# Zeros for the slot rows from another queue, and two jobs moved within a step

**Profile.** How to read it: one execution, slowest core, us unless ns; L and a number is a source line. 1 busy time by engine, 2 the same in 40 slices (tenths; PEclk the granted TensorE clock), 3 DMA queues, 4 the chain that set the end, 5 groups by cost and what they waited for, 6 DMA issues and landing times.

```text
span 1499.3 us, 19578 instructions
## 1 busy us (share of the span) xinstructions
PE 1167.6 (78%) x5708; PEld 866.9 (58%) x5708; DVE 1311.4 (87%) x1773; ACT 943.6 (63%) x1454; POOL 934.4 (62%) x724
## 2 busy tenths in 40 slices
PE   3703788778888789879988989799879988988730
PEld 2301456445555467668676767677667766767620
DVE  6208889798987999999999999999999999999746
ACT  1302654535445457888879888887888889769400
POOL 0000478798877666876667767776877777677700
PEclk9855799999999999999999999999999999999865
DMA  9799244556545456766667656666666667567488
GB/s 343 225 221 211 70 142 152 192 190 200 169 155 195 139 167 214 232 201 230 198 221 232 213 201 246 203 207 223 231 202 234 195 218 230 188 234 247 146 275 293
DMA packets 138984, 310.52 MB, mean 207 GB/s; under 512 B 13872, under 2 KB 74944, under 8 KB 138752
## 3 DMA queue, kind: packets, MB, share of 16 engines
q1 hardware_dynamic: 98848, 248.35, 50.4%
q10 hardware_dynamic: 29472, 32.05, 8.6%
q0 software_dynamic: 10560, 28.90, 5.0%
HBM read 243.59 MB, written 65.65 MB: 206 GB/s over the span
## 4 chain that ended last, share of the span: by engine, by line
PE 28%; DVE 21%; issue 17%; POOL 15%; ACT 11%; ACTq 3%; DMA 3%; DVEq 1%; POOLq 0%; SPq 0%
POOL scanbuf L1087 10%; DVE scanbuf L1154 7%; DVE y L1143 6%; PE fh L560 5%; PE fh L649 5%; PE y L690 4%; POOL slot_inputs L1071 3%; ACTq L788 3%; ACT L809 3%; ACT scanbuf L886 3%; PE po L631 2%; PE po L593 2%; PE fh L671 2%; DVE region L1164 2%; PE po L582 1%
## 5 line engine op out<-in xcount | busy, mean ns | idle before, releaser
L1087 POOL TENSOR_TENSOR scanbuf<-scanbuf,spreadbuf 128x1024 f32<-128x1024 f32 x256 | 602.4, 2353 | 286.1 <-DVE y L1143 280.6
L886 ACT ACTIVATE scanbuf<-region,am 128x512 f32<-128x512 f32 x512 | 340.2, 715 | 222.7 <-DVE scanbuf L1154 171.1
L1154 DVE TENSOR_TENSOR_SCAN scanbuf<-scanbuf,state,y 128x512 f32<-128x512 f32 x384 | 468.8, 1261 | 0.0
L1143 DVE TENSOR_TENSOR y<-region,spreadbuf 128x512 f32<-128x512 f32 x512 | 357.1, 741 | 0.0
L690 PE MATMUL y<-ident,scanbuf 128*128 128x128 f32 x2048 | 282.7, 283 | 90.5 <-POOL scanbuf L1087 89.7
L690 PEld LDWEIGHTS y<-ident,scanbuf 128*128 128x128 f32 x2048 | 241.6, 146 | 143.3 <-POOL scanbuf L1087 123.6
L649 PE MATMUL fh<-moebuf,wp 128*128 128x256 f32 x992 | 252.3, 400 | 32.8 <-ACT moebuf L892 30.3
L649 PEld LDWEIGHTS fh<-moebuf,wp 128*128 128x128 f32 x992 | 191.7, 200 | 84.3 <-ACT moebuf L892 40.8
L1093 POOL DMA_INDIRECT expert_outputs<-moebuf,iy x124 | 156.1, 1259 | 24.4 <-issue 18.5
L1077 POOL COPY state<-scanbuf 128x2 f32<-128x2 f32 x192 | 57.2, 298 | 154.8 <-DVE scanbuf L1154 154.1
L1154 DVE TENSOR_TENSOR_SCAN scanbuf<-scanbuf,y 128x512 f32<-128x512 f32 x128 | 148.5, 1200 | 0.3 <-ACT scanbuf L886 0.3
(11 more groups left out here) (135 smaller groups left out, 1454.7 us busy)
## 6 DMA issues: line engine op xcount, KB each, us to landing
spreadbuf<-bc_rows SPq DMA_DIRECT2D x256, 512.0 KB, 4.8
wp<-in_packs SPq DMA_DIRECT2D x62, 514.0 KB, 5.3
slot_inputs<-zero ACTq DMA_DIRECT2D x4, 3983.5 KB, 43.6
moebuf<-slot_inputs SPq DMA_DIRECT2D x62, 257.0 KB, 5.3
wp<-in_packs SPq DMA_DIRECT2D x62, 257.0 KB, 4.9
region<-expert_outputs ACTq DMA_DIRECT2D x24, 512.0 KB, 5.8
partial_sums<-xa SPq DMA_DIRECT2D x16, 512.0 KB, 5.9
xa<-partial_sums SPq DMA_DIRECT2D x16, 512.0 KB, 5.4
```

The lines of the kernel that those rows point to most:

```text
L886: e = sa.activation(dA[q % DAR][:, i, :], delta[:, d, :], ACT.Exp, scale=am[:, at:at + 1])
L1087: gp.tensor_tensor(hC[q % 3], h[q % 3], Cb[k % 2], ALU.mult).then_inc(s_hC, 1)
L1143: dv.tensor_tensor(dBu[i][:, :], du[:, d, :], Bb[k % 2][:, i, :], ALU.mult).then_inc(s_dBu, 1)
L1154: dv.tensor_tensor_scan(h[q % 3][:, i, :], dA[q % DAR][:, i, :], dBu[i][:, :], 0.0 if first else state[:, at:at + 1], ALU.mult, ALU.add).t ...
```

**Timings so far.**

| | before |
|---|---|
| median time | 1504.88 us |
| profiled execution | 1501.14 us |
| its span | 1499.3 us |
| PE busy | 1167.6 us (78%) |
| DVE busy | 1311.4 us (87%) |
| ACT busy | 943.6 us (63%) |
| POOL busy | 934.4 us (62%) |
| zeros, ACTq, 4 transfers | 3983.5 KB each, 43.6 us from issue to landing |

**Reference program.**

```python
xn = (x - mean) / sqrt(var + 1e-5)                       # 2 x 2048 x 256
# branch 1: a selective scan
x_, res = split(xn @ W_in)                               # 512 channels each
u = silu(causal_conv(x_, 4 taps) + conv_b)
delta, Bm, Cm = split(u @ W_x)                           # 64, 16, 16
delta = softplus(delta @ W_dt + b_dt)
# per channel and state n of 16, for each token t in order:
state = exp(delta * A) * state + delta * B_t * u
y_t = sum_n(state * C_t)
branch1 = ((y + u * D) * silu(res)) @ W_out
# branch 2: 15 experts, the best 3 for each token, and one shared expert
scores = softmax(xn @ gate_w.T); top 3, weights rescaled to sum 1
yexp = (gelu(g) * xh * mult) @ fc2.T + fc2_b             # width 256 inside, for the chosen three
shared = (gelu(gs) * xs * s_mult) @ s_fc2.T + s_fc2_b    # width 512 inside, every token
out = x + branch1 + weighted sum of yexp + shared
```

**Change tried.** The zeros come from the start of the buffer `gated` (2048 words per partition, first used for its own purpose in the main loop) instead of one row of 257 words that is read again and again. GpSimd clears that buffer first, waits until the four loads of x have landed, and issues 18 transfers, each of seven rows per partition (the last of five), 7 x 257 words side by side at either end. ScalarE issues none. `take_back`, the first that writes to `gated`, waits for the zeros. TensorE's jobs for the shared expert stand directly behind the sum over states, ahead of the side jobs. VectorE's `add_out` stands at the end of its step.

```diff
--- before.py
+++ after.py
@@ -66,6 +66,7 @@
     xn_dram = dram("xn_rows", [NC, P, NT * DM])
     part = dram("partial_sums", [NC, P, NT * DM])
     ROW = DM + 1
+    ZR = ND * TC // ROW
     TRASH = 2 * ST
     x_slots = dram("slot_inputs", [SLOT_TILES * ST, ROW])
     y_rows = dram("expert_outputs", [TRASH + TOPK * B * L, DM])
@@ -100,7 +101,6 @@
         dsk = sb("dsk", [P, ND])
         dskip = sb("dskip", [P, ND, P])
         b2 = sb("b2", [E + 1, DM])
-        zero = sb("zero", [P, ROW])
 
         region = sb("region", [P, TT * DM])
         xall = region
@@ -161,7 +161,9 @@
         w1 = [w[:, W1:B1].rearrange("p (k f) -> p k f", k=KM) for w in wp]
         w2 = [w[:, W2:MU].rearrange("p (k f) -> p k f", k=NF) for w in wp]
         act = sb("act", [P, ND, TC])
-        gated = sb("gated", [P, ND, TC])
+        gatedbuf = sb("gatedbuf", [P, ND * TC])
+        gated = gatedbuf[:, :].rearrange("p (d t) -> p d t", d=ND)
+        zero = gatedbuf[:, 0:ZR * ROW].rearrange("p (r d) -> p r d", d=ROW)
         moebuf = sb("moebuf", [P, 4 * NT * ROW])
         stage = [moebuf[:, i * NT * ROW:(i + 1) * NT * ROW].rearrange("p (t d) -> p t d", d=ROW) for i in range(4)]
         xs = [moebuf[:, i * NST * ROW:(i + 1) * NST * ROW].rearrange("p (t d) -> p t d", d=ROW) for i in range(2)]
@@ -265,6 +267,7 @@
         s_gv = sem("gathered_steps")
 
         ROWS = SLOT_TILES * ST // P
+        fills = [(lo, min(ZR, ROWS - lo)) for lo in range(0, ROWS, ZR)]
         CR = 2 * ND
         NCONST = 15 * 16
         INIT = 4
@@ -717,6 +720,15 @@
                 c, r = s // 32, s % 32
                 if s >= 2:
                     state_sum(s - 2)
+                sc, step = shared_at(s)
+                if step in (0, 1):
+                    shared_in(sc, 2 * step, 0)
+                    shared_in(sc, 2 * step + 1, 0)
+                elif step in (2, 3):
+                    shared_in(sc, 2 * step - 4, 1)
+                    shared_in(sc, 2 * step - 3, 1)
+                elif step is not None:
+                    shared_out(sc, step // 2 - 2, step % 2)
                 if r == 0:
                     step_project(c, 2)
                 elif r == 2:
@@ -743,15 +755,6 @@
                     turn_back(c, 1)
                 elif r == 24 and c + 1 < NC:
                     step_project(c + 1, 1)
-                sc, step = shared_at(s)
-                if step in (0, 1):
-                    shared_in(sc, 2 * step, 0)
-                    shared_in(sc, 2 * step + 1, 0)
-                elif step in (2, 3):
-                    shared_in(sc, 2 * step - 4, 1)
-                    shared_in(sc, 2 * step - 3, 1)
-                elif step is not None:
-                    shared_out(sc, step // 2 - 2, step % 2)
                 if tile_at(s, 0) is not None:
                     expert_gate(tile_at(s, 0))
                 if tile_at(s, 4) is not None:
@@ -782,12 +785,6 @@
             sa.wait_ge(s_var, 1)
             sa.activation(dev[:, :], var[:, :], ACT.Sqrt).then_inc(s_sd, 1)
 
-            slots_by_p = x_slots.rearrange("(p r) d -> p r d", p=P)
-
-            def zero_fill(first, rows):
-                sa.dma_start(slots_by_p[:, first:first + rows, :], zero[:, :].unsqueeze(1).to_broadcast([P, rows, ROW]))\
-                    .then_inc(s_zf, 16)
-
             def copy_xnT(c):
                 sa.wait_ge(s_T, c + 1)
                 if c >= 4:
@@ -836,6 +833,8 @@
 
             def take_back(c, d):
                 sa.wait_ge(s_sf, after("back", c, d))
+                if c == 0 and d == 0:
+                    sa.wait_ge(s_zf, len(fills) * 16)
                 sa.activation(gated[:, d, :], po[:, :], ACT.Copy).then_inc(s_sv, 1)
 
             def take_weights(c):
@@ -929,9 +928,6 @@
                         sa.wait_ge(s_const, NCONST)
                     take_inx(0, c - 2)
             copy_logits(NC - 1)
-            sa.wait_ge(s_init, INIT)
-            for i in range(4):
-                zero_fill(i * (ROWS // 4), ROWS // 4)
             for j in range(ND):
                 silu_u(0, j)
             exp_and_log()
@@ -1044,12 +1040,18 @@
 
         @block.gpsimd
         def _(gp):
-            gp.memset(zero[:, :], 0.0).then_inc(s_init, 1)
+            gp.memset(gatedbuf[:, :], 0.0).then_inc(s_init, 1)
             gp.memset(ones[:, :], 1.0).then_inc(s_init, 1)
             gp.memset(one_e[:, :], 1.0).then_inc(s_init, 1)
             gp.memset(comb[:, :], 1.0).then_inc(s_init, 1)
 
             gp.sem_inc(s_ga, CR)
+            for i in range(4):
+                gp.wait_ge(s_xq[i], 16)
+            gp.wait_ge(s_init, INIT)
+            slots_by_p = x_slots.rearrange("(p r) d -> p r d", p=P)
+            for lo, n in fills:
+                gp.dma_start(slots_by_p[:, lo:lo + n, :], zero[:, 0:n, :]).then_inc(s_zf, 16)
 
             def spread(turn, k, j, half):
 
@@ -1058,7 +1060,7 @@
                 unit = turn * (4 * TOPK) + k * 4 + j
                 if half == 0:
                     if unit == 0:
-                        gp.wait_ge(s_zf, 4 * 16)
+                        gp.wait_ge(s_zf, len(fills) * 16)
                     if turn == 0:
                         gp.wait_ge(s_slot, k + 1)
                     if k == 0:
@@ -1299,6 +1301,7 @@
                     tap(0, pair + 1, k)
             keep_halo(0)
 
+            dv.wait_ge(s_init, INIT)
             dv.wait_ge(s_lgf, NC)
             fr.chain(dv.tensor_copy(tables[0], fh[2][:, 0:TT * E]))
             dv.sem_inc(s_lgc, 1)
@@ -1387,8 +1390,6 @@
                     expert_product(tile_at(q, 3))
                 if r in (0, 1) and c > 0:
                     gate(c - 1, 2 + r)
-                elif r in (5, 7) and c > 0:
-                    add_out(c - 1, r // 2 - 2)
                 elif r in (16, 17):
                     gate(c, r - 16)
                 if tile_at(q, 1) is not None:
@@ -1430,6 +1431,8 @@
                         add_log(c + 1, 1)
                     elif r == 30:
                         make_du(c + 1, 1)
+                if r in (5, 7) and c > 0:
+                    add_out(c - 1, r // 2 - 2)
             for s in range(NQ, FIRST + PERIOD * (SLOT_TILES - 1) + 4):
                 if tile_at(s, 3) is not None:
                     expert_product(tile_at(s, 3))
```

**Effect.** Run time went down by 2.7%.

| | before | after |
|---|---|---|
| median time | 1504.24 us (4 runs) | 1465.22 us (4 runs, 1458.01 to 1467.88) |
| ratio | | 0.9729, 95% interval 0.9688 to 0.977 |
| profiled span | 1499.3 us | 1465.1 us |
| first product by C on GpSimd, from the start | 157.1 us | 128.0 us |
| from there to the last one (256 steps) | 1257.6 us | 1251.2 us |

The table's last three lines split the 34.2 us between the two spans: 29.1 us come from the front part, 6.4 us from the loop, and 1.3 us are lost behind it.

A forecast was written before the change was run, and what follows sets the result against it. The prediction took the front part as bound by ScalarE's instruction order, its queue held 47.81 us by four zero transfers, and VectorE as waiting for shared matmuls in the loop's first quarter: 1504.9 - 47.8 + 8 - 7 = 1458 us, range 1445 to 1475.

The forecast's parts named there:

- the whole gain on the queue: Front part: taking the zeros' issue off ScalarE gives back nearly all of the 47.8 us, since GpSimd is free.
- 8 us for DMA contention: Front part: zeros sharing the DMA engines with constants and row stores give back 8 us of the gain, up to 20.
- The step that failed: Front part: zeros are about 47 us of traffic against some 10 us free DMA time before 62 us; 8 us estimated.
- I take 7 us of the 37.5: Main loop's first quarter: TensorE's shared jobs ahead of side jobs cut 7 us of VectorE's 37.5 us wait for shared matmuls.
- Side jobs come later, yet ScalarE has slack there: Main loop: TensorE's side jobs are delayed by the shared jobs, but ScalarE has slack; no term in the sum.
- The moved output sum: Main loop's first quarter: moving VectorE's output sum is worth nothing by itself, as its wait was 0.9 us.
- The way to end slower: Zero packets crowd out constants and first stores, front part loses its gain, side jobs delay loop: about 1512 us; slower 0.02.
- in time, as forecast: Main loop: the zeros should still land before the loop's eighth step needs them.

**Why the prediction was right, and where its sum was off.**

- **The main cause: ScalarE's queue no longer holds the zeros.** The prediction said that their issue from ScalarE bound the front part. This was right. Before, four transfers held ScalarE for 47.81 us and VectorE waited 49.25 us. With the zeros moved to GpSimd in long transfers, and the old orders kept, the kernel's ratio was 0.9784, the exponential started at 84.98 us instead of 114.95 us, and its trace was 29.0 us shorter, of the 34.2 us of the whole change. GpSimd, with no other work then, issued the transfers in 9.88 us.
- **Leaving the queue was not the only way to this gain.** With the long transfers issued by ScalarE itself, in the old place, the hold was 21.82 us, and the kernel took 1463.85 us, ratio 0.9695, no worse than the whole change: 25.6 us in the front part instead of 29.15, and 12.8 us in the loop instead of 6.4. The prediction put the whole gain on the queue and did not ask what the new shape was worth there. Short rows from GpSimd were not tried.
- **The prediction's 8 us for DMA contention was too small by more than half.** It named the mechanism, that constants and stores of rows share the engines with long packets, and allowed up to 20 us. It measured 47.8 - 29.15 = 18.7 us. With the zeros held back until those transfers had landed (40.89 us instead of 16.91 us) the exponential came 17.7 us sooner and the kernel took 1444.36 us, ratio 0.9561 against 0.9729. The step that failed counted bytes against free DMA time and then guessed how much of the lateness would reach the path. What counts is whose bytes go first: SyncE's queue fell from 7.22 to 1.42 MB between 20 and 40 us. From 44 to 54 us it passed as many packets as GpSimd's (416 and 413), and the longer packets of zeros had 62.7% of the engines. Its stores of rows took 34.5 us to land instead of 5.5, and the first two of them stood directly on ScalarE's path, where they ended a wait of 21.31 us.
- **"I take 7 us of the 37.5"**, for TensorE's shared jobs ahead of its side jobs, was near what the whole change shows, 6.4 us over the loop, and in part by luck. The two new orders without the new zeros gave more: 10.0 us in the trace and a ratio of 0.9914, which is 13 us; VectorE's wait for the shared matmuls fell from 37.5 to 21.4 us there, and to 25.7 us in the whole change. Up to step 48 the two kernels had gained nearly the same (5.8 and 6.1 us). From there to step 52 the orders alone gained 3.1 us more and the whole change 0.6 us. Why isn't shown. It isn't the early steps: up to step 12 both ran slower than before, by 1.3 and 1.7 us.
- **"Side jobs come later, yet ScalarE has slack there"** failed in one step: VectorE waited 3.25 us for a ScalarE result that a late side job had delayed.
- **The moved output sum** was put at nothing, from a wait of 0.9 us. No run moved it alone. With TensorE's side jobs later it still waited only 1.8 us in the shared stage.
- **The way to end slower**, at about 1512 us, asked that contention eat all of the 47.8 us. It ate 18.7, since ScalarE's path waited long for these first two stores only: from its first copy of a projection to its last copy of logits it took 26.7 us (53.74 to 80.40), and 26.1 us before (36.23 to 62.30). The zeros were there in time, as forecast: the last had landed at 85.6 us, before the loop's first product by C at 128.0 us.
- The sum with measured terms is -47.8 + 18.7 - 6.4 + 1.3 = -34.2 us, the difference of the two spans, where the forecast was -47 us. The forecast of 1458 us lies 7 us below the measured median of 1465.22 us, within the range of 1445 to 1475 us. By the spans its sum is nearly 13 us off; the medians differ by 5 us more than the spans, because the profiled executions were not at their medians.

**What to carry to other kernels.**

A large transfer that nobody needs soon was cheap here only where its issue stood on an idle engine's queue and its bytes met no transfer that somebody waited for: the same 16.3 MB cost 47.8 us as short rows in the busy engine's queue, 21.8 us as long rows there, 18.7 us as long rows issued too early from the idle one, and about 1 us when these were held back until the early loads and stores had landed. Before starting bulk traffic, list what is in flight and who waits for it, and look at packet lengths as well as bytes. In an engine that works in program order, put the job whose result another engine waits for in this step ahead of the jobs that have slack; here that was worth 6.4 to 10.0 us, although one job with less slack than thought cost 3 us in its step.

**What the runs showed of the hardware beyond what was expected.**

- ScalarE's hold followed how fast the zeros drained when they went out as rows of 1028 bytes. On the chip of the experiments the kernel with the old zeros was held for 53.22 us instead of 47.81 us; the windows of that kernel show 201 GB/s during it, where the kernel before moved 220 GB/s from 62 to 110 us. By these rates some 10.7 and 10.5 MB of the 16.3 MB had gone when ScalarE was free (an estimate). In transfers of seven rows it was held only 21.82 us, while its windows showed 388 GB/s:

```profile
62.00:84.00 22.00, 2.58 (x18) 1.86 (x16) 1.97 (x3) 0.59 (x1) 0.00 (x0) 0.62 0.94 388
```

  16.3 MB in 21.82 us would be 747 GB/s, so here ScalarE was free at 84.56 us, long before the last transfer had landed at 104.7 us, and it was held neither by bytes alone nor by packets alone. What does set it wasn't tried.
- With packets of seven rows the same engines moved nearly double: 388 GB/s against 201 to 220 GB/s for single rows, both with a DMA share above 0.9. The long packets also came from a larger source, where one row had been read again and again; the two were not parted.
- The delayed constants and stores cost TensorE its clock too. It was left without work for 5.49 us until the last constant was there at 38.29 us, and for 8.45 us until ScalarE had taken its first result at 55.06 us. In the windows around these two places the granted clock was 0.50, its lower level (1.2 GHz), and each time four 128x512 projections took 3.78 us, where they had taken 1.98 us before. With the zeros held back the clock stayed at 1.00 from 38 to 62 us.

```profile
38.00:42.00 4.00, 3.71 (x5) 1.54 (x6) 0.87 (x4) 0.00 (x0) 0.00 (x0) 0.50 1.03 428
...
54.00:58.00 4.00, 2.94 (x4) 1.40 (x5) 0.75 (x1) 2.56 (x5) 0.00 (x0) 0.50 1.02 421
```
